# Where the probabilities of an attention kernel are split: before or after they are transposed

## The chip, the cores and the metric

The kernel runs on one core of a Trainium2 chip. The metric is the device time of one execution in microseconds (us). An engine is called here by its name or by the profile's short one: TensorE (PE; its weight loads are PEld), VectorE (DVE), ScalarE (ACT), GpSimd (POOL), SyncE (SP).

## The reference

A gated cross-attention and a gated feed-forward part follow each other. `x` and the context are 16 sequences of 256 rows and 512 columns; attention has 16 heads of 128 columns.

```python
q = (layernorm(x) @ Wq).reshape(b, sq, H, HD) * (1.0 / np.sqrt(HD))
k = (ctx @ Wk).reshape(b, skv, H, HD)
v = (ctx @ Wv).reshape(b, skv, H, HD)
scores = jnp.einsum('bqhd,bkhd->bhqk', q, k)
attn = jax.nn.softmax(scores, axis=-1)
y = jnp.einsum('bhqk,bkhd->bqhd', attn, v).reshape(b, sq, H * HD) @ Wo
x = x + jnp.tanh(g_xattn[0]) * y
# then: x + tanh(g_ffn) * a feed-forward of 2048 hidden columns with quantized weights and inputs
```

## The kernel before

All of the attention's matmuls are float32 products made of float16 halves. A value is split into a high half (its float16 rounding) and a low half (the rest, again as float16), and a product is the sum of three matmuls, `PAIRS = ((HI, HI), (HI, LO), (LO, HI))`. So each intermediate that goes into a matmul has to be split: ScalarE mostly writes the high half when it copies a bank out of PSUM, and VectorE the low one.

The attention runs over 256 steps, one for each head of each sequence (`n` counts them; `b` is the sequence, `k` the group of four heads, `i` the head in its group). Steps overlap over five heads. In step `n` TensorE issues, in this order and always in order:

1. the query projection of head `n` (12 matmuls, 256 columns wide, line 848),
2. the transposition of the probabilities of head `n-3` (`turn_probs`, line 885),
3. the scores of head `n-1` (6 matmuls, line 874),
4. the key projection of head `n` (12 matmuls),
5. the values, probabilities times V, of head `n-3` (6 matmuls, line 893).

After the fourth head of a group come 24 matmuls of 512 columns of the V projection (line 862). In the first group of a sequence the second step also transposes the next `x` (line 838), and the fourth, between scores and key projection, makes the output of the sequence before (`output`, 96 matmuls of 512 columns, line 904) and transposes the next context.

ScalarE in step `n`: the high half of queries and keys of `n-1` (line 466), the high half of O of `n-4` (line 470), the two exponentials of `n-2` with their sums (`softmax`, line 453), the copy of the transposed probabilities of `n-3` (`pt_copy`, line 461). VectorE in step `n`: the low half of queries and keys of `n-1` (line 701), the low half of O of `n-4` (line 707), the probabilities of `n-2` (`probabilities`: factor, reciprocal, two normalizations into float16, two low halves; lines 685 to 697), then the row maximum and its negative for `n-1` (lines 678 and 680), for which the exponentials of `n-1` wait. GpSimd has little to do there: once a sequence it takes the low half of `x` (line 339).

The probabilities thus go: `Pf` (float32, out of the exponential, two buffers), `Ps` (high and low halves, two buffers), eight transpositions of 128x128 float16 blocks into one PSUM bank that is read as float16 (`PTp16`), one copy of 128x1024 float16 to `PT`, from which the values read. Engines are tied by semaphores; the order on each engine is the order in which the code issues. In the last sequence ScalarE also sums the absolute feed-forward weights (`sum_abs`, line 511) in 12 of the 16 steps. Then follows the feed-forward part, lines 980 to 1464.

Of the kernel before, what the change touches and what calls it, by code (L numbers as in the profile page):

```python
# [26 lines left out]
P = 128  # L27
# [53 lines left out]
def attention(nc, sh, x, ctxt, gate, wq, wk, wv, wo, x1):  # L81
# [9 lines left out]
    LAG = 3  # L91
    SCALE = 1.0 / float(np.sqrt(HD))
    assert (NT, KT, NQ, LAG) == (2, 4, 4, 3) and S == 256 and D == 512 and sh.width == KT * HD_ALL == 2 * NT * HD_ALL

    with ExitStack() as ctx:
# [23 lines left out]
        Ps = sb("Ps", [P, 2, 2, NT, S], F16)  # L119
        PT = sb("PT", [P, 2, NT, S], F16)  # L120
        ident = sb("ident", [P, P], F16)
        wpart = sb("wpart", [P, 4, 4], F32)
# [20 lines left out]
        PTp16 = PTp[:, :].bitcast(F16)  # L143
# [9 lines left out]
        ident_zero, ident_done, power_done = sem("ident_zero"), sem("ident_done"), sem("power_done")  # L153
# [9 lines left out]
        ssc_done, rinv_done, p_hi, p_lo = sem("ssc_done"), sem("rinv_done"), sem("p_hi"), sem("p_lo")  # L163
        pt_done, pt_out, pv_done, o_hi, o_lo = (sem(n) for n in ("pt_done", "pt_out", "pv_done", "o_hi", "o_lo"))
# [154 lines left out]
        def _(pool):  # L319
# [6 lines left out]
                                    pattern=[[-1, P]], channel_multiplier=1).then_inc(ident_done, 1)  # L326
            pool.wait_ge(power_done, 2)
# [52 lines left out]
        def _(act):  # L380
# [19 lines left out]
            def weight_squares(j, c):  # L400

                n = ORDER[j]
                act.wait_ge(w_in[n][c], 16)
                if n == "q":
                    junk = Ps[:, :, :, :, :].rearrange("p b a t k -> p (b a t k)").bitcast(BF16)
                    act.wait_ge(wsq_done, CHUNKS * j + c)
                else:
                    junk = w_sb[n][:, HI, c * CW:(c + 1) * CW].bitcast(BF16)
                nc.scalar.activation(junk, w_f32[STAGE[n]][:, c * CW:(c + 1) * CW], ACT.Square, accum_out=wpart[:, j, c:c + 1]).then_inc(wsq_done, 1)
# [38 lines left out]
            def softmax(n, i):  # L448

                wait(act, nb_done, n + 1)  # L450
                wait(act, p_lo, n - 1)
# [6 lines left out]
            def pt_copy(n):  # L458
                wait(act, pt_done, n + 1)
                wait(act, pv_done, n)  # L460
                nc.scalar.activation(PT[:, :, :, :].rearrange("p a t q -> p (a t q)"), PTp16[:, :], ACT.Copy).then_inc(pt_out, 1)  # L461
# [78 lines left out]
        def _(dve):  # L540
# [141 lines left out]
            def probabilities(n, i):  # L682
# [6 lines left out]
                wait(dve, pt_done, n - 1)  # L689
                for t in range(NT):  # L690
                    last = nc.vector.tensor_scalar(Ps[:, i % 2, HI, t, :], Pf[:, i % 2, t, :], rinv[:, i % 2, t:t + 1], None, ALU.mult)
                last.then_inc(p_hi, 1)
                wait(dve, p_hi, n + 1)
                for t in range(NT):
                    last = nc.vector.scalar_tensor_tensor(Ps[:, i % 2, LO, t, :], Pf[:, i % 2, t, :], rinv[:, i % 2, t:t + 1],  # L695
                                                          Ps[:, i % 2, HI, t, :], ALU.mult, ALU.subtract)
                last.then_inc(p_lo, 1)
# [21 lines left out]
            def head_step(n, b, k, i, first_quad, with_v):  # L719
# [8 lines left out]
                if live(2):  # L728
                    probabilities(n - 2, i)
                if live(1):  # L730
# [66 lines left out]
            def finish():  # L797
                for lag in range(LAG + 1):
                    n = NALL + lag
                    o_low(n - 4, NH - 4 + lag)  # L800
                    if lag < 2:
                        probabilities(n - 2, n % 2)
                    if lag < 1:
# [25 lines left out]
        def _(pe):  # L829
# [48 lines left out]
            def turn_probs(n, i):  # L878
                wait(pe, p_lo, n + 1)
                wait(pe, pt_out, n)  # L880
                for part in (HI, LO):
                    for kt in range(NT):
                        for t in range(NT):
                            at = (part * NT + kt) * S + t * P
                            last = nc.tensor.transpose(PTp16[:, at:at + P], Ps[:, i % 2, part, t, kt * P:(kt + 1) * P], ident[:, :])  # L885
                last.then_inc(pt_done, 1)

            def values(n, h):
                wait(pe, pt_out, n + 1)
# [24 lines left out]
            pe.wait_ge(ident_done, 1)  # L914

# [578 lines left out]
```

## Time and profile before

| | us |
|---|---|
| three runs | 2416.97, 2417.05, 2422.82 |
| median | 2417.05 |
| span of the profiled execution | 2416.5 |
| TensorE busy in it | 2231.7 (92%) |
| VectorE busy | 1652.8 (68%) |
| ScalarE busy | 1315.7 (54%) |
| GpSimd busy | 366.5 (15%) |

The profile is one execution of the kernel; its span is from its first to its last instruction. The share of busy time says how long at least one instruction of an engine was in work. Matmuls overlap in the array, so one that is shown as 219 ns long may be followed by the next after a quarter of that. How much a group of them costs is read from the starts of it and of the group behind it. Some rows end in what the engine waited for before it, in brackets.

### The profile page before, as it was taken

What the parts mean: (1) busy time and instruction counts of PE and PEld (TensorE: products, weight loads), DVE (VectorE), ACT (ScalarE), POOL (GpSimd) and SP (SyncE); (2) the same over time, 40 slices, a digit from 0 to 9 for tenths busy, and PEclk for the clock granted to TensorE, in tenths of its full rate; (3) what the DMA queues carried; (4) which work ended last, traced back from release to release, by engine and by line L of the source; (5) the groups of instructions that cost most, each with busy time, mean ns of one, the idle gap of its engine ahead of it and who ended that gap; (6) DMA issues with size and microseconds to landing.
All of it is one profiled execution on the core that took longest, in us unless ns stands there. A gap on an engine that the chain in (4) does not pass through costs nothing. (4 is left out here: it accounts for less than half of the span.)

```text
span 2416.5 us, 54501 instructions
## 1 busy us (share of the span) xinstructions
PE 2231.7 (92%) x17216; PEld 1552.1 (64%) x17216; DVE 1652.8 (68%) x4064; ACT 1315.7 (54%) x2588; POOL 366.5 (15%) x392
## 2 busy tenths in 40 slices
PE   2279999999999999999999999999999968999997
PEld 1157686777777686867676867777776744444443
DVE  3477575766666675766665757666664768999996
ACT  4446363544445363545453635444453967777775
POOL 0100000000000000000000000000000017777774
PEclk9689999999999999999999999999999989999999
DMA  6210000000000101000000000000000640111110
GB/s 251 105 53 9 27 9 26 9 26 10 25 17 17 35 0 35 0 35 0 35 9 26 9 26 9 26 9 26 1 18 18 224 177 23 39 43 43 40 38 27
DMA packets 44986, 93.88 MB, mean 39 GB/s; under 512 B 2832, under 2 KB 2832, under 8 KB 43792
## 3 DMA queue, kind: packets, MB, share of 16 engines
q1 hardware_dynamic: 44944, 93.33, 11.0%
q8 instruction: 25, 0.41, 0.1%
q14 instruction: 17, 0.14, 0.0%
HBM read 76.55 MB, written 16.78 MB: 39 GB/s over the span
## 5 line engine op out<-in xcount | busy, mean ns | idle before, releaser
L848 PE MATMUL ps<-xcT,w_q 128*128 (+1 forms) x3072 | 378.4, 273 | 20.0 <-DVE w_q L633 20.0
L862 PE MATMUL ps<-w_v,xcT 128*128 (+1 forms) x1536 | 348.9, 384 | 34.8 <-DVE w_v L633 17.1
L848 PE MATMUL ps<-xcT,w_k 128*128 (+1 forms) x3072 | 380.7, 274 | 0.0
L466 ACT ACTIVATE QK<-ps 128x512 f16<-128x512 f32 x256 | 155.1, 606 | 361.5 <-PE ps L848 361.5
L848 PEld LDWEIGHTS ps<-xcT,w_q 128*128 (+1 forms) x3072 | 300.3, 98 | 68.6 <-issue 20.5
L904 PE MATMUL ps<-w_o,VO 128*128 128x512 f16 x1536 | 334.6, 379 | 1.9 <-DVE VO L707 1.9
L848 PEld LDWEIGHTS ps<-xcT,w_k 128*128 (+1 forms) x3072 | 301.7, 98 | 36.4
L453 ACT ACTIVATE Pf<-ps,nb_,bscl 128x256 f32<-128x256 f32 x512 | 286.0, 571 | 30.1 <-DVE nb_ L680 25.9
L862 PEld LDWEIGHTS ps<-w_v,xcT 128*128 (+1 forms) x1536 | 151.7, 99 | 209.2 <-issue 23.5
L461 ACT ACTIVATE PT<-ps 128x1024 f16<-128x1024 f16 x256 | 264.8, 1034 | 29.0 <-PE ps L885 27.5
L612 DVE SCALAR_TENSOR_TENSOR VO<-ps,VO 128x512 f32 (+1 forms) x128 | 88.1, 691 | 277.8 <-ACT VO L397 277.8
L904 PEld LDWEIGHTS ps<-w_o,VO 128*128 128x128 f16 x1536 | 150.2, 98 | 179.2 <-DVE VO L707 2.2
L695 DVE SCALAR_TENSOR_TENSOR Ps<-Pf,rinv,Ps 128x256 f16<-128x256 f32 x512 | 239.0, 508 | 9.0
L874 PE MATMUL ps<-QK 128*128 128x256 f16 x1536 | 211.2, 274 | 33.8 <-DVE QK L701 32.7
L397 ACT ACTIVATE VO<-ps 128x512 f32 (+1 forms) x128 | 76.1, 596 | 293.6 <-PE ps L862 293.6
L1425 PE MATMUL fps<-w_o,xT 128*128 128x512 bf16 x1024 | 233.2, 381 | 2.5 <-ACT xT L1191 1.5
L339 POOL TENSOR_TENSOR split<-xraw,split 128x512 f16<-128x512 f32 x32 | 40.7, 1290 | 1157.3 <-ACT split L386 1157.3
L893 PE MATMUL ps<-PT,VO 128*128 128x256 f16 x1536 | 210.2, 273 | 1.8 <-ACT PT L461 1.8
L701 DVE SCALAR_TENSOR_TENSOR QK<-ps,QK 128x512 f16<-128x512 f32 x256 | 175.7, 686 | 13.1 <-ACT QK L466 13.1
L1133 POOL TENSOR_TENSOR w_k<-hf,lnw 128x512 f32<-128x512 f32 x128 | 173.3, 1363 | 70.5 <-DVE hf L1285 70.5
L678 DVE TENSOR_REDUCE mx<-ps 128x2 f32<-128x512 f32 x256 | 175.0, 684 | 2.0 <-PE ps L874 1.5
L1425 PEld LDWEIGHTS fps<-w_o,xT 128*128 128x128 bf16 x1024 | 99.2, 98 | 117.3 <-issue 2.2
(138 smaller groups left out, 2903.4 us busy)
## 6 DMA issues: line engine op xcount, KB each, us to landing
xraw<-in_x_dram SPq DMA_DIRECT2D x16, 512.0 KB, 3.3
craw<-in_ctx_dram SPq DMA_DIRECT2D x16, 512.0 KB, 3.5
VO<-in_L_xattn_Wo_dram SPq DMA_DIRECT2D x8, 1024.0 KB, 6.9
resid<-in_x_dram SPq DMA_DIRECT2D x16, 512.0 KB, 3.4
x<-resid SPq DMA_DIRECT2D x16, 512.0 KB, 2.8
out_dram<-x1t SPq DMA_DIRECT2D x32, 256.0 KB, 2.0
x1t<-x SPq DMA_DIRECT2D x26, 256.0 KB, 2.7
w_o<-in_L_xattn_Wv_dram SPq DMA_DIRECT2D x4, 1024.0 KB, 12.0
```

The lines of the kernel that those rows point to most:

```text
L453: last = nc.scalar.activation(Pf[:, i % 2, t, :], Sp[i % 2][:, t * S:(t + 1) * S], ACT.Exp, bias=nb_[:, i % 2, t:t + 1], scale=bscl[:, 0:1 ...
L461: nc.scalar.activation(PT[:, :, :, :].rearrange("p a t q -> p (a t q)"), PTp16[:, :], ACT.Copy).then_inc(pt_out, 1)
L678: nc.vector.tensor_reduce(mx[:, i % 2, :], Sp[i % 2][:, :].rearrange("p (t k) -> p t k", t=NT), AX.X, ALU.max).then_inc(mx_done, 1)
L695: last = nc.vector.scalar_tensor_tensor(Ps[:, i % 2, LO, t, :], Pf[:, i % 2, t, :], rinv[:, i % 2, t:t + 1], Ps[:, i % 2, HI, t, :], ALU.m ...
L701: nc.vector.scalar_tensor_tensor(QK[:, i % 2, LO, :], QKp[i % 2][:, :], PROJ_SCALE, QK[:, i % 2, HI, :], ALU.mult, ALU.subtract).then_inc( ...
L848: last = nc.tensor.matmul(QKp[i % 2][:, side * S:(side + 1) * S], w[:, pw, kt, bass.ds(h * P, P)], xcT[:, bass.ds(par, 1), side, pm, kt, : ...
L862: last = nc.tensor.matmul(MISC[t][:, :], xcT[:, bass.ds(par, 1), 1, pm, kt, t * P:(t + 1) * P].rearrange("p a q -> p (a q)"), w_view["v"][ ...
L874: last = nc.tensor.matmul(Sp[i % 2][:, t * S:(t + 1) * S], QK[:, i % 2, pq, t * P:(t + 1) * P], QK[:, i % 2, pk, S:2 * S], start=((pq, pk) ...
L893: last = nc.tensor.matmul(Op[:, 0:S], V[:, pv, kt, bass.ds(h * P, P)], PT[:, pp, kt, :], start=(kt == 0 and (pv, pp) == PAIRS[0]), stop=(k ...
L904: last = nc.tensor.matmul(MISC[t][:, :], OT[:, h, po, t * P:(t + 1) * P], wo_view[:, pw, h, :], start=(h == 0 and (po, pw) == PAIRS[0]), s ...
L1133: nc.gpsimd.tensor_tensor(z[:, i, c * CH:(c + 1) * CH], hf[:, c % 2, :], lnw[:, c * CH:(c + 1) * CH], ALU.mult).then_inc(z_done, 1)
L1425: last = nc.tensor.matmul(bank[c % 2][:, :], xT[:, i, k, :], w[:, k, c * CH:(c + 1) * CH], start=(k == 0), stop=(k == KD - 1))
```

## The change

The normalization now writes float32 into `Pf` itself. TensorE transposes `Pf` as four 128x128 float32 blocks, with a float32 identity (`ident32`, which GpSimd copies from the float16 one at the start), and they fill the same bank. The split is made when the bank is left: ScalarE copies it to the high half of `PT` (128x512 float32 to float16), and VectorE then subtracts that from the bank for the low half (`pt_low`, issued in step `n` for head `n-3`, behind `probabilities` of `n-2`). Values and the next transposition wait for the low half (`pt_lo`), where they waited for ScalarE's copy (`pt_out`). The exponential of head `n` waits for the transposition of `n-2` (`pt_done`) instead of its low half. `Ps` is gone; a buffer `Wjunk` takes the unused outputs of a reduction at the start that went to it.

```diff
-        Ps = sb("Ps", [P, 2, 2, NT, S], F16)
+        Wjunk = sb("Wjunk", [P, CWIDTH], BF16)
+        ident32 = sb("ident32", [P, P], F32)
-        PTp16 = PTp[:, :].bitcast(F16)
...
+            pool.wait_ge(ident_done, 1)
+            nc.gpsimd.tensor_copy(ident32[:, :], ident[:, :]).then_inc(ident32_done, 1)
...
             def softmax(n, i):
                 wait(act, nb_done, n + 1)
-                wait(act, p_lo, n - 1)
+                wait(act, pt_done, n - 1)
...
             def pt_copy(n):
                 wait(act, pt_done, n + 1)
                 wait(act, pv_done, n)
-                nc.scalar.activation(PT[:, :, :, :].rearrange("p a t q -> p (a t q)"), PTp16[:, :], ACT.Copy).then_inc(pt_out, 1)
+                nc.scalar.activation(PT[:, HI, :, :].rearrange("p t q -> p (t q)"), PTp[:, :], ACT.Copy).then_inc(pt_hi, 1)
...
                 wait(dve, rinv_done, n + 1)
-                wait(dve, pt_done, n - 1)
-                for t in range(NT):
-                    last = nc.vector.tensor_scalar(Ps[:, i % 2, HI, t, :], Pf[:, i % 2, t, :], rinv[:, i % 2, t:t + 1], None, ALU.mult)
-                last.then_inc(p_hi, 1)
-                wait(dve, p_hi, n + 1)
-                for t in range(NT):
-                    last = nc.vector.scalar_tensor_tensor(Ps[:, i % 2, LO, t, :], Pf[:, i % 2, t, :], rinv[:, i % 2, t:t + 1],
-                                                          Ps[:, i % 2, HI, t, :], ALU.mult, ALU.subtract)
-                last.then_inc(p_lo, 1)
+                for t in range(NT):
+                    last = nc.vector.tensor_scalar(Pf[:, i % 2, t, :], Pf[:, i % 2, t, :], rinv[:, i % 2, t:t + 1], None, ALU.mult)
+                last.then_inc(p_norm, 1)
+
+            def pt_low(n):
+                wait(dve, pt_hi, n + 1)
+                nc.vector.tensor_tensor(PT[:, LO, :, :].rearrange("p t q -> p (t q)"), PTp[:, :],
+                                        PT[:, HI, :, :].rearrange("p t q -> p (t q)"), ALU.subtract).then_inc(pt_lo, 1)
...
                 if live(2):
                     probabilities(n - 2, i)
+                if live(3):
+                    pt_low(n - 3)
...
             def turn_probs(n, i):
-                wait(pe, p_lo, n + 1)
-                wait(pe, pt_out, n)
-                for part in (HI, LO):
-                    for kt in range(NT):
-                        for t in range(NT):
-                            at = (part * NT + kt) * S + t * P
-                            last = nc.tensor.transpose(PTp16[:, at:at + P], Ps[:, i % 2, part, t, kt * P:(kt + 1) * P], ident[:, :])
+                wait(pe, p_norm, n + 1)
+                wait(pe, pt_lo, n)
+                for kt in range(NT):
+                    for t in range(NT):
+                        at = kt * S + t * P
+                        last = nc.tensor.transpose(PTp[:, at:at + P], Pf[:, i % 2, t, kt * P:(kt + 1) * P], ident32[:, :])
                 last.then_inc(pt_done, 1)
...
             def values(n, h):
-                wait(pe, pt_out, n + 1)
+                wait(pe, pt_lo, n + 1)
```

On VectorE, in the first head of a later group (`Pf` and `Ps` are the probabilities, `rinv` the reciprocal of their sum, `mx` and `nb_` the row maximum and its negative), before:

```order
103 L685 TENSOR_SCALAR ssc<-ssum 128x2 [waits exp_done]
104 L687 RECIPROCAL rinv<-ssc 128x2 [waits ssc_done]
105 L691 TENSOR_SCALAR Ps<-Pf,rinv 128x256 [waits pt_done,rinv_done]
106 L691 TENSOR_SCALAR Ps<-Pf,rinv 128x256
107 L695 SCALAR_TENSOR_TENSOR Ps<-Pf,rinv,Ps 128x256 [waits p_hi]
108 L695 SCALAR_TENSOR_TENSOR Ps<-Pf,rinv,Ps 128x256
109 L678 TENSOR_REDUCE mx<-ps 128x2 [waits s_done]
110 L680 TENSOR_SCALAR nb_<-mx,bscl 128x2 [waits mx_done]
```

The same place now:

```order
100 L688 TENSOR_SCALAR ssc<-ssum 128x2 [waits exp_done]
101 L690 RECIPROCAL rinv<-ssc 128x2 [waits ssc_done]
102 L693 TENSOR_SCALAR Pf<-Pf,rinv 128x256 [waits rinv_done]
103 L693 TENSOR_SCALAR Pf<-Pf,rinv 128x256
104 L203 REGISTER_ALU
105 L698 TENSOR_TENSOR PT<-ps,PT 128x512 [waits pt_hi]
106 L681 TENSOR_REDUCE mx<-ps 128x2 [waits s_done]
107 L683 TENSOR_SCALAR nb_<-mx,bscl 128x2 [waits mx_done]
```

One subtraction of the head before, which waits for ScalarE's copy, stands where the two low halves of this head stood; the row maximum behind it waits its turn.

On TensorE, from the transposition to the values of the fourth head of the very first group (`ident` is the identity, `PT` the transposed probabilities, `VO` holds V), before:

```order
39 L885 MATMUL ps<-ident,Ps 128x128 [waits p_lo]
40 L885 MATMUL ps<-ident,Ps 128x128 x7
41 L874 MATMUL ps<-QK 128x256 [waits exp_done,qk_lo]
42 L874 MATMUL ps<-QK 128x256 x5
43 L838 MATMUL ps<-ident,split 128x128 [waits turned_out,split_hi,split_lo]
44 L838 MATMUL ps<-ident,split 128x128 x7
45 L848 MATMUL ps<-xcT,w_k 128x256 x12
46 L838 MATMUL ps<-ident,split 128x128 [waits turned_out,split_hi,split_lo]
47 L838 MATMUL ps<-ident,split 128x128 x7
48 L893 MATMUL ps<-PT,VO 128x256 [waits pt_out]
```

The same place now:

```order
39 L890 MATMUL ps<-ident,Pf 128x128 [waits p_norm]
40 L890 MATMUL ps<-ident,Pf 128x128 x3
41 L880 MATMUL ps<-QK 128x256 [waits exp_done,qk_lo]
42 L880 MATMUL ps<-QK 128x256 x5
43 L844 MATMUL ps<-ident,split 128x128 [waits turned_out,split_hi,split_lo]
44 L844 MATMUL ps<-ident,split 128x128 x7
45 L854 MATMUL ps<-xcT,w_k 128x256 x12
46 L844 MATMUL ps<-ident,split 128x128 [waits turned_out,split_hi,split_lo]
47 L844 MATMUL ps<-ident,split 128x128 x7
48 L898 MATMUL ps<-PT,VO 128x256 [waits pt_lo]
```

The order stands; eight transpositions have become four, and the values wait for another semaphore.

## Rows read from the trace of the kernel before

**Rows 1.** Stretches: length, busy us (instructions) by engine, granted clock, DMA share, GB/s
```profile
146.60:148.20 1.60, 1.59 (x9) 0.85 (x7) 1.60 (x3) 0.00 (x0) 0.00 (x0) 0.50 0.81 228
160.00:1842.60 1682.60, 1672.48 (x13739) 1245.03 (x13738) 1114.49 (x2883) 835.88 (x1852) 54.18 (x68) 1.00 0.05 17
```

**Rows 2.** Timeline, TensorE, a later group: start us, us, instruction
```profile
618.37 1.47 PE L848 MATMUL ps<-xcT,w_q 128*128 x12
619.68 0.61 PE L885 MATMUL ps<-ident,Ps 128*128 128x128 f16 x8
620.12 0.82 PE L874 MATMUL ps<-QK 128*128 128x256 f16 x6
...
622.09 0.82 PE L893 MATMUL ps<-PT,VO 128*128 128x256 f16 x6
622.74 1.47 PE L848 MATMUL ps<-xcT,w_q 128*128 x12
...
627.12 1.47 PE L848 MATMUL ps<-xcT,w_q 128*128 x12
```

**Rows 3.** Waits of TensorE, 140 to 1950: us in total, times, longest
```profile
PE ps L874 <- DVE QK L701: 12.9, 16, 2.1
```

**Rows 4.** Groups by form: count, busy us, mean ns, idle before
```profile
L461 ACT ACTIVATE PT<-ps 128x1024 f16<-128x1024 f16 x256 | 264.8, 1034 | 29.0 <-PE ps L885 27.5
...
L701 DVE SCALAR_TENSOR_TENSOR QK<-ps,QK 128x512 f16<-128x512 f32 x256 | 175.7, 686 | 13.1 <-ACT QK L466 13.1
...
L691 DVE TENSOR_SCALAR Ps<-Pf,rinv 128x256 f16<-128x256 f32 x512 | 157.8, 351 | 9.0
...
L466 ACT ACTIVATE QK<-ps 128x512 f16<-128x512 f32 x256 | 155.1, 606 | 361.5 <-PE ps L848 361.5
```

**Rows 5.** Timeline, VectorE, third head of that group
```profile
628.94 0.17 DVE L685 TENSOR_SCALAR ssc<-ssum 128x2 f32<-128x2 f32 x1 [0.43 <-ACT Pf L453]
...
629.34 0.62 DVE L691 TENSOR_SCALAR Ps<-Pf,rinv 128x256 f16<-128x256 f32 x2
629.99 0.88 DVE L695 SCALAR_TENSOR_TENSOR Ps<-Pf,rinv,Ps 128x256 f16<-128x256 f32 x2
```

**Rows 6.** Line 559, normalization of x in place: ns min/median/max
```profile
L559 DVE TENSOR_SCALAR xraw<-xraw,mv,rstd x32: 536/540/543, 24.2 to 1636.8; 128x512 f32<-128x512 f32 x32
```

**Rows 7.** Timeline, TensorE, the output of a sequence
```profile
589.61 20.88 PE L904 MATMUL ps<-w_o,VO 128*128 128x512 f16 x96
```

**Rows 8.** Timeline, first group of that sequence: TensorE, VectorE, GpSimd
```profile
576.59 1.47 PE L848 MATMUL ps<-xcT,w_q 128*128 x12
...
579.20 0.83 PE L874 MATMUL ps<-QK 128*128 128x256 f16 x6 [0.68 <-DVE QK L701]
...
582.72 1.47 PE L848 MATMUL ps<-xcT,w_q 128*128 x12
...
575.64 1.86 DVE L695 SCALAR_TENSOR_TENSOR Ps<-Pf,rinv,Ps 128x256 f16<-128x256 f32 x2
...
578.46 0.68 DVE L701 SCALAR_TENSOR_TENSOR QK<-ps,QK 128x512 f16<-128x512 f32 x1
...
576.07 2.45 POOL L339 TENSOR_TENSOR split<-xraw,split 128x512 f16<-128x512 f32 x2 [82.72 <-ACT split L386]
```

**Rows 9.** Timeline, ScalarE, first and third head of the group of rows 2
```profile
619.32 0.57 ACT L453 ACTIVATE Pf<-ps,nb_,bscl 128x256 f32<-128x256 f32 x1
...
627.43 0.38 ACT L470 ACTIVATE VO<-ps 128x256 f32 x1 [0.17 <-PE ps L893]
627.71 0.56 ACT L453 ACTIVATE Pf<-ps,nb_,bscl 128x256 f32<-128x256 f32 x1
```

**Rows 10.** Timeline, TensorE, last sequence
```profile
1882.83 1.47 PE L848 MATMUL ps<-xcT,w_q 128*128 128x256 f16 x12
...
1887.49 1.47 PE L848 MATMUL ps<-xcT,w_q 128*128 128x256 f16 x12
```

**Rows 11.** Line 893, weight loads of the values: ns min/median/max
```profile
L893 PEld LDWEIGHTS ps<-PT,VO x1536: 95/98/147, 146.6 to 1943.8; 128*128 x144, 128*128 128x128 f16 x48
```

More of the change, by code:

```diff
@@ L91, in attention @@
     LAG = 3
+    CWIDTH = 2048
     SCALE = 1.0 / float(np.sqrt(HD))
@@ L152, in attention @@
         gate_in, gate_tanh, konst_a, konst_done = sem("gate_in"), sem("gate_tanh"), sem("konst_a"), sem("konst_done")
-        ident_zero, ident_done, power_done = sem("ident_zero"), sem("ident_done"), sem("power_done")
+        ident_zero, ident_done, ident32_done, power_done = sem("ident_zero"), sem("ident_done"), sem("ident32_done"), sem("power_done")
         x_in, c_in, resid_in, x1_out = sem("x_in"), sem("c_in"), sem("resid_in"), sem("x1_out")
@@ L162, in attention @@
         s_done, mx_done, nb_done, exp_done = sem("s_done"), sem("mx_done"), sem("nb_done"), sem("exp_done")
-        ssc_done, rinv_done, p_hi, p_lo = sem("ssc_done"), sem("rinv_done"), sem("p_hi"), sem("p_lo")
-        pt_done, pt_out, pv_done, o_hi, o_lo = (sem(n) for n in ("pt_done", "pt_out", "pv_done", "o_hi", "o_lo"))
+        ssc_done, rinv_done, p_norm = sem("ssc_done"), sem("rinv_done"), sem("p_norm")
+        pt_done, pt_hi, pt_lo, pv_done, o_hi, o_lo = (sem(n) for n in ("pt_done", "pt_hi", "pt_lo", "pv_done", "o_hi", "o_lo"))
         y_done, y_out = sem("y_done"), sem("y_out")
@@ L404, in weight_squares @@
                 if n == "q":
-                    junk = Ps[:, :, :, :, :].rearrange("p b a t k -> p (b a t k)").bitcast(BF16)
+                    junk = Wjunk[:, :]
                     act.wait_ge(wsq_done, CHUNKS * j + c)
@@ L802, in finish @@
                         probabilities(n - 2, n % 2)
+                    if lag < 3:
+                        pt_low(n - 3)
                     if lag < 1:
@@ L914, in _ @@
             pe.wait_ge(ident_done, 1)
+            pe.wait_ge(ident32_done, 1)
             for t in range(NT):
```

## The prediction

> **What bounds the kernel now.** I first read the stretches of the span. From 160 to 1842.6 us (the attention loop) TensorE is busy for 1672.5 of 1682.6 us at the full clock, 1.00 [rows 1]. The timeline of TensorE then shows of what a head consists, by start times: query projection 618.37 to 619.68, the eight transposes to 620.12, scores and key projection to 622.09, values to 622.74 [rows 2]. That is 4.37 us a head with nothing idle, and 0.44 us of it are transposes: 8 at 55.6 ns each. The 219 ns that the groups give for one are its whole way through the array, not its share of time. So a shorter ScalarE or VectorE instruction gains nothing by itself; it must shorten TensorE's stream, or a wait of it. The chain that ended last lies behind 1950 us, in the feed-forward part, which the change leaves alone. The waits of TensorE in the loop are few: scores for QK from VectorE, 12.9 us in 16 waits [rows 3], nearly one for each sequence.
>
> One profiled execution gives the durations. Its span is 2416.5 us, the median of the runs 2417.05; so 0.6 us lie around it, which I leave as they are.
>
> **What each part costs on its engine, per head.**
> - ScalarE: the copy out of PSUM falls from 1.03 us (1024 wide) to 0.61 us, by the row of a 128x512 float32 to float16 copy [rows 4]: -0.43 us.
> - VectorE: the two low halves (0.88 us for both) go [rows 5]. The one subtraction of 128x512 that comes instead is of the shape of QK's low half, 686 ns [rows 4]. The two normalizations now write float32; 351 ns each before [rows 4]. An in-place float32 TENSOR_SCALAR of 512 columns takes 540 ns, far less than twice 351 [rows 6], so I keep 351.
> - TensorE: 8 transposes go (-0.44 us), 4 of float32 come. No float32 operand stands in any row of TensorE. Bounds by rows: from below 55.6 ns, as the float16 ones; from above 216 ns, the step of a 512-column matmul, (20.88 - 0.38) / 95 [rows 7], that is, four bytes moved in four passes. I take 55.6 ns, so 0.22 us for the four and -0.22 us a head. The reason is weak: a transposition moves words and needs no products of halves.
>
> The Trainium skill has two rules on this. "FP8 and Floating Point Precision", section TensorE Precision Notes, gives a true float32 product four passes; "TensorE: Matmul & The Clock Gate", section Terms, says that trn2's transpose mode is four times faster for float32. Together they make one pass, 55.6 ns here; the first alone would make the +98 us of rival C. No row of this case shows which.
>
> - GpSimd: one 128x128 copy before its first real work. Its subtraction of 128x512 takes 1.2 us (2.45 for two [rows 8]), so a quarter of that is 0.3 us. I take +0.5 us at the start, with nothing and 1.2 us as bounds; that engine leads to the first transposes, so no more than this is lost.
> - Nothing else moves; no DMA is touched.
>
> **The new wait.** Values no longer wait for ScalarE's copy but for VectorE's subtraction, which stands behind the normalization of the next head, which waits for that head's exponential. Behind the subtraction stand the row maximum, QK's low half and O's low half, for which the next exponential and scores wait; as the two low halves before it are gone, they come earlier than before (0.80 us against about 0.62). Take T as the start of a query projection.
>
> *First head of a group of four.* ScalarE first drains the V projection, so its exponential starts at 619.32, T+0.95 [rows 9]. The ready time: exponential to sum 1.23 (627.71 to 628.94), sum to normalization 0.40 (628.94 to 629.34), the two normalizations 0.54 (the second starts 0.27 after the first, 0.62 - 0.35), subtraction 0.69, hand-over to TensorE 0.06 (QK's low half ends at 579.14, scores start at 579.20 [rows 8]) [rows 5, 9]. Together T+3.87. Before, values start at T+3.72 (622.09). So this head is 0.15 to 0.17 us longer, not shorter: +0.16.
>
> *The other three.* The wait closes a ring: values 0.65 (622.09 to 622.74), to the O copy 0.31 (T at 627.12, 627.43), O copy to exponential 0.28, and from there as above 1.23 + 0.40 + 0.54 + 0.69 + 0.06 [rows 2, 5, 9]. That is 4.16 us; TensorE's own stream would be 4.37 - 0.22 = 4.15. I take 4.18, a hundredth for the hand-overs: -0.19 us each.
>
> So a group of four gains 3 x 0.19 - 0.16 = 0.41 us, where the transposes alone would give 0.89.
>
> *First group of a sequence.* In its second head, scores wait: by the steps of the head above the transposes are through 1.75 us after 576.59, at 578.35, but scores start at 579.20, 0.85 us later; the head takes 6.13 us (576.59 to 582.72). The cause is one row before: the low halves, which overlap GpSimd's splitting, take 1.86 instead of 0.88 us [rows 8]. They are gone, and the subtraction that follows there has started at about 575.5, before that overlap begins. So 0.85 + 0.22 = 1.07 us are gained. With +0.16 for the first head, -0.19 and, as xcT's copy is in VectorE's way, -0.15 for the last two: -1.25 us.
>
> *Sum.* A sequence: 3 x 0.41 + 1.25 = 2.48 us; 15 of them 37.2 us. In the last sequence ScalarE also sums the feed-forward weights, and 12 heads take 4.66 us each (1882.83 to 1887.49 [rows 10]) at ScalarE's pace; a copy shorter by 0.43 us makes 4.23: 12 x 0.43 = 5.2 us. Start +0.5. Together -41.9, from 2416.5 to 2374.6, plus the 0.6 around: 2375.2; I say 2376.
>
> **Rivals.**
> - *B, a float32 transpose costs 111 ns, as two float16 ones: the count halves, the time doesn't.* Against it: a float16 weight load takes 147 ns at half clock, where the very first values run (0.50), and 98 at full [rows 1, 11]. The 49 ns between are about the 53 that 128 columns take at 2.4 GHz, so the load already goes column by column, and only a load of half that rate would be in the way. Stream 4.37 as before; first heads +0.16 x 4, the wait of 0.85 gone: -0.21 a sequence, -3; the last sequence 12 x (4.66 - 4.38) = -3.4; +0.5. 2411 us.
>  The Trainium skill speaks for B ("TensorE: Matmul & The Clock Gate", sections Weight-path perf modes and LDWEIGHTS): the fast weight load is not for float32, and a plain one takes the columns over 1.2 GHz. An estimate by that page is 107 ns for each, 0.43 us for four, which is B again. The 49 ns above speak against a fast load being lost.
> - *C, four passes at 222 ns (slower than before).* The stream of a head becomes 4.37 + 0.44 = 4.82 us and hides every new wait; from above about 115 ns a transpose this decides alone. A sequence: 16 x 0.445 - 0.85 = +6.3, 15 of them 94; the last +3.7. 2515 us. For it: nothing in rows forbids it, and the kernel's float16 halves are there because float32 products are dear. Against it: a transposition has no products.
> - *E, the weight load of float32 is not drawn ahead.* Now it starts before the transposes end and costs nothing. If each pays 98 + 56 = 154 ns, four are 0.62 us, +0.17 a head: 15 x (16 x 0.17 - 0.85) = +28, the last -1.4. 2444 us.
> - *D, the ring becomes the bound.* If the float32 write makes a normalization as long as a low half (0.40 a piece, by 0.88 for two), the ring is 4.16 + 0.26 = 4.42, over the old 4.37, even with cheap transposes. First heads +0.42, others +0.05: 3 x 0.57 for the later groups, -0.3 for the first, +1.4 a sequence, 21 in all, less 3 in the last. 2435 us. Against it is the 540 ns row [rows 6].
>
> **Chances.** My forecast (one pass, ring at 4.18) 0.50; B 0.17; C 0.17; E 0.09; D 0.07. A measurement of this kernel tells about 0.3% (7 us) from no change. Faster: the forecast 0.50 and a third of B, 0.56. Same: the rest of B, 0.11. Slower: C, E, D, 0.33. The forecast's own range is 2362 to 2395: the start and the ring's hundredths below (4.15 for 4.18 on some 165 heads is 5 us, and the first head's 0.16 can be less), transposes of up to 80 ns and a subtraction 0.05 longer above. The range for 8 in 10 takes in B, D and E and leaves C out: 2362 to 2446.
>
> **What the profile after would show.** One pass: the first score matmul starts 0.22 us after the first transpose, and a head from the second on starts every 4.16 to 4.2 us. TensorE then shows a new wait of values for VectorE's subtraction, in all some 64 x 0.4 us in first heads and hundredths in others. The 16 waits of scores are gone. In the last sequence a head takes about 4.23 us. B would show 0.44 us between those starts, C 0.89, E 0.6. D would show normalizations over 400 ns. The forecast is wrong if a float32 transpose costs over 90 ns, or if the subtraction takes well over 0.69 us; if the first heads are not longer than before, the wait was mis-sized and the gain is larger.

## The result

The changed kernel takes 2429.3 us (median of 4 runs, 2423.83 to 2432.16) beside 2417.45 us for the kernel before (median of 4, 2416.97 to 2422.82): a ratio of 1.0039, 95% interval 1.0024 to 1.0055. It is 0.4% slower, some 12 us, where 41 us less were forecast. The profiled execution was the fastest of the four (2423.83 us, span 2421.9 us), so its span shows less of the difference than the medians do; the steps of the loop show it better.

TensorE's timeline after the change, in the same head as [rows 2] (start us, us, instruction):

```profile
617.45 1.47 PE L854 MATMUL ps<-xcT,w_q 128*128 x12
618.75 0.60 PE L890 MATMUL ps<-ident,Pf 128*128 128x128 f32 x4
619.19 0.82 PE L880 MATMUL ps<-QK 128*128 128x256 f16 x6
619.85 1.47 PE L854 MATMUL ps<-xcT,w_k 128*128 x12
621.41 0.83 PE L898 MATMUL ps<-PT,VO 128*128 128x256 f16 x6
```

From the first transposition to the first score matmul 0.44 us pass (618.75 to 619.19), as with eight float16 ones before (619.68 to 620.12). The granted clock is 1.00 here as there:

```profile
160.00:1842.60 1682.60, 1668.76 (x12660) 1223.39 (x12659) 1049.11 (x2616) 724.54 (x1828) 51.77 (x68) 1.00 0.05 17
```

So a float32 transposition costs 109 ns of TensorE's time, not the 55.6 that I took: half as many, each twice as dear. And values start 1.56 us after the key projection (619.85 to 621.41), where 12 matmuls take 1.31: they wait. The waits of TensorE in the loop (us in total, times, longest), to be held against [rows 3]:

```profile
PEld ps L898 <- issue: 23.6, 47, 1.4
...
PE ps L898 <- DVE PT L698: 11.6, 45, 1.1
...
PE ps L880 <- DVE QK L703: 2.5, 2, 1.8
```

The 16 waits of scores for QK (12.9 us) are down to 2, and 45 waits of values for the new subtraction stand in their place. The groups by form (count, busy us, mean ns, idle before):

```profile
L698 DVE TENSOR_TENSOR PT<-ps,PT 128x512 f16<-128x512 f32 x256 | 175.0, 683 | 10.4 <-ACT PT L464 10.3
L693 DVE TENSOR_SCALAR Pf<-Pf,rinv 128x256 f32<-128x256 f32 x512 | 157.7, 351 | 9.0
L890 PE MATMUL ps<-ident,Pf 128*128 128x128 f32 x1024 | 153.7, 273 | 0.0
L464 ACT ACTIVATE PT<-ps 128x512 f16<-128x512 f32 x256 | 153.2, 598 | 43.9 <-PE ps L890 43.6
L890 PEld LDWEIGHTS ps<-ident,Pf 128*128 128x128 f32 x1024 | 119.8, 141 | 3.0
```

Subtraction 683 ns, normalization 351, copy 598: the three durations that I had taken from other rows (686, 351, 606) hold. Where the loss lies is seen from the starts of the transpositions, head by head, over a whole sequence (sequence 7, counted from 0; us from one head's transpositions to the next's; the fourth column of a later group holds the V projection, that of the first group output and V projection):

| kernel | first group | second | third | fourth | sum |
|---|---|---|---|---|---|
| before | 4.38 6.12 4.38 31.27 | 4.38 4.38 4.37 9.56 | 4.38 4.37 4.38 9.56 | 4.37 4.38 4.38 9.55 | 114.21 |
| after | 4.72 5.52 4.37 31.19 | 4.63 4.37 4.36 9.63 | 4.81 4.37 4.36 9.65 | 4.81 4.37 4.37 9.64 | 115.17 |

So +0.34, +0.25, +0.43 and +0.44 us in the four first heads, 0.07 to 0.09 in the three steps of later groups that hold the V projection (V steps below), -0.60 in the second head, -0.08 in the output, -0.01 in ordinary heads: +0.96 us. Sequences 1 to 13 lose 12.0 us so, sequence 14 loses 0.6, and the last gains 1.6 (99.71 to 98.09): +11.0, against the 11.9 between the medians. A second trace of the changed kernel (after_again, below) gives +12.6, since its last sequence takes 99.48.

**Why first heads lose more than the 0.16 us forecast.** Here is the first head of the third group after the change: ScalarE, then VectorE, then TensorE.

```profile
640.72 0.60 ACT L400 ACTIVATE VO<-ps 128x512 f32 x1 [1.98 <-PE ps L868]
641.29 0.38 ACT L473 ACTIVATE VO<-ps 128x256 f32 x1
641.57 0.56 ACT L456 ACTIVATE Pf<-ps,nb_,bscl 128x256 f32<-128x256 f32 x1
...
642.80 0.17 DVE L688 TENSOR_SCALAR ssc<-ssum 128x2 f32<-128x2 f32 x1
643.20 0.62 DVE L693 TENSOR_SCALAR Pf<-Pf,rinv 128x256 f32<-128x256 f32 x2
643.73 0.68 DVE L698 TENSOR_TENSOR PT<-ps,PT 128x512 f16<-128x512 f32 x1
...
640.43 1.47 PE L854 MATMUL ps<-xcT,w_q 128*128 x12
644.58 0.83 PE L898 MATMUL ps<-PT,VO 128*128 128x256 f16 x6 [0.27 <-DVE PT L698]
```

The chain is the one that the prediction wrote down, and its steps 1.23, 0.40 and 0.53 us are as read from before. Two of its numbers are off. The exponential starts at T+1.14 (641.57 less 640.43), not T+0.95. That stood in the trace of before as well; I had read the second group, the only one where it is 0.95 (618.40 less 617.45 after the change, against T+1.15 and T+1.14 in the first and the fourth). In the third group of before:

```profile
642.19 0.56 ACT L453 ACTIVATE Pf<-ps,nb_,bscl 128x256 f32<-128x256 f32 x1
...
641.05 1.47 PE L848 MATMUL ps<-xcT,w_q 128*128 x12
```

And from the end of the subtraction (644.41) to the first value matmul pass 0.17 us, not 0.06. With both, the four first heads come out of the prediction's own formula: +0.16 + 0.10 = 0.26 in the second group (measured 0.25), 0.16 + 0.19 + 0.10 = 0.45 in the third and fourth (0.43, 0.44), and 0.16 + 0.19 = 0.35 in the first (0.34), where the hand-over is still 0.06 (a subtraction there ends at 580.27, and values start at 580.33).

**Why the second head gains 0.60 and not 1.07.** The same stretch as [rows 8], after: VectorE, GpSimd, TensorE.

```profile
574.97 0.68 DVE L698 TENSOR_TENSOR PT<-ps,PT 128x512 f16<-128x512 f32 x1
575.57 0.68 DVE L681 TENSOR_REDUCE mx<-ps 128x2 f32<-128x512 f32 x1
576.29 1.09 DVE L683 TENSOR_SCALAR nb_<-mx,bscl 128x2 f32<-128x2 f32 x1
...
575.09 2.28 POOL L342 TENSOR_TENSOR split<-xraw,split 128x512 f16<-128x512 f32 x2 [83.87 <-ACT split L389]
...
578.78 1.47 PE L854 MATMUL ps<-xcT,w_k 128*128 x12
580.33 0.83 PE L898 MATMUL ps<-PT,VO 128*128 128x256 f16 x6
```

The low halves that GpSimd held up are gone, but the next VectorE instruction in GpSimd's way is: a 128x2 one takes 1.09 us for 0.23. It ends at 577.38, with GpSimd's second subtraction (577.37); the exponential waits for it, and values come 0.24 us late (580.33, for 580.09 behind 1.31 us of key projection).

### The profile page after: what moved, and what is told of

Same layout as the page of the kernel before. It is cut to its first block and busy times, and to the rows that moved or that the text cites. A ratio compares the mean times of both kernels' runs of the same rounds, so it can differ in the third digit from the quotient of the medians.

```text
span 2421.9 us, 51944 instructions
## 1 busy us (share of the span) xinstructions
PE 2240.0 (92%) x16192; PEld 1540.8 (64%) x16192; DVE 1595.0 (66%) x3808; ACT 1206.7 (50%) x2588; POOL 364.5 (15%) x393
## 5 line engine op out<-in xcount | busy, mean ns | idle before, releaser
L698 DVE TENSOR_TENSOR PT<-ps,PT 128x512 f16<-128x512 f32 x256 | 175.0, 683 | 10.4 <-ACT PT L464 10.3
L898 PEld LDWEIGHTS ps<-PT,VO 128*128 (+1 forms) x1536 | 142.5, 98 | 53.5 <-issue 23.6
L464 ACT ACTIVATE PT<-ps 128x512 f16<-128x512 f32 x256 | 153.2, 598 | 43.9 <-PE ps L890 43.6
```

The source lines that it names most:

```text
L464: nc.scalar.activation(PT[:, HI, :, :].rearrange("p t q -> p (t q)"), PTp[:, :], ACT.Copy).then_inc(pt_hi, 1)
L698: nc.vector.tensor_tensor(PT[:, LO, :, :].rearrange("p t q -> p (t q)"), PTp[:, :], PT[:, HI, :, :].rearrange("p t q -> p (t q)"), ALU.sub ...
L898: last = nc.tensor.matmul(Op[:, 0:S], V[:, pv, kt, bass.ds(h * P, P)], PT[:, pp, kt, :], start=(kt == 0 and (pv, pp) == PAIRS[0]), stop=(k ...
```

## The experiments

All times are medians; ratios are to the kernel before on the same chip. Steps are read as in the table above, in sequence 7.

**after_again: the changed kernel once more.** 2428.86 us, ratio 1.0037 (1.0024 to 1.0051); a sequence takes 115.14 us. It serves as the base for what follows.

**swap: VectorE's low half ahead of the two normalizations, in every head.**

```diff
+                if low is not None:
+                    pt_low(low)
                 wait(dve, rinv_done, n + 1)
                 for t in range(NT):
...
-                    probabilities(n - 2, i)
-                if live(3):
-                    pt_low(n - 3)
+                    probabilities(n - 2, i, n - 3 if live(3) else None)
```

> Changed kernel, but VectorE takes the low half of head n-3 ahead of the two normalizations of head n-2, not behind them. Theory W: the first heads of a group (4.64 to 4.81 us for 4.37) are long because the subtraction stands behind the normalizations; it then ends some 0.25 us sooner in them, at about 3.7 us after the head's start for 3.72 needed, and a sequence falls from 115.13 to about 113.6 us: 2404 to 2408 us in all. Rival: the first heads are long because ScalarE's exponential comes late, and all behind it; then the copy of ScalarE, not the normalization, is what the subtraction waits for, the first heads stay over 4.6 us and the time within 5 us of the changed kernel's.

Measured: 2423.52 us, 1.0024 (1.0015 to 1.0033). Steps 4.63 6.29 4.37 31.72, then 4.37 4.36 4.37 9.55 in all later groups; 114.96 in all. Later groups lose the whole wait, V steps too, as theory W said, but its time (2404 to 2408 us) was missed. The first group gives most of the gain back: the normalization now stands beside GpSimd's work, and QK's low half and the scores behind it come late. (Why the output step takes 31.72 for 31.19 is left open.) In the swapped kernel's timeline:

```profile
573.10 2.42 DVE L695 TENSOR_SCALAR Pf<-Pf,rinv 128x256 f32<-128x256 f32 x2
...
577.03 0.83 PE L880 MATMUL ps<-QK 128*128 128x256 f16 x6 [0.80 <-DVE QK L705]
```

**early_exp: the exponential of a group's last head ahead of ScalarE's drain of the V projection.**

```diff
-                if live(2):
+                if live(2) and i > 0:
                     softmax(n - 2, i % 2)
...
                     qk_high(n, i)
+                    softmax(n - 1, 0)
                     if with_v:
```

> Changed kernel, but at the end of a group ScalarE makes the next exponential before it drains the V projection, not behind it. Everything in the first head of the next group can then start before TensorE does. Theory W (a wait of values for the chain exponential, normalization, subtraction): first heads 4.37 us, and with them the 0.07 us go that the V projection takes longer; a sequence about 113.5 us, 2402 to 2408 us in all. Rival (the first heads are long for a reason on TensorE, such as the weight load of float32): they stay at 4.64 to 4.81.

Measured: 2415.89 us, 0.9987 (0.9978 to 0.9996). Steps 4.43 5.52 4.37 31.19, 4.37 4.37 4.36 9.63, and in the last two groups 4.67 and 4.66 for the first head; 114.31. The time expected (2402 to 2408 us) was missed. In the second group the first head's wait goes entirely, so the exponential's late start is its cause; in the third and fourth group the factor then stands behind VectorE's own work for V and O, until 640.68, and 0.30 us stay. The V steps keep their 9.63, in the second group too, against the expectation.

**interleave: each float32 transposition between two 256-column score matmuls.**

```diff
+                        if between is not None:
+                            next(between, None)
                         last = nc.tensor.matmul(Sp[i % 2]..., QK..., QK...)
```

> Changed kernel, but each of the four float32 transpositions stands before one of the first four score matmuls, not all four before the scores. Theory L (the weight load of a float32 block is slow, 141 ns for 98, and sets the 109 ns step): behind a matmul of 256 columns the load is hidden, a transposition costs 55 ns, and from the first one to the key projection it takes 0.88 us for 1.09; the time falls by 20 to 45 us. Theory S (a float32 block streams through at half rate, as 256 columns; its record of 273 ns is that of a 256-column matmul): 1.09 us stay, and the time is within 4 us of the changed kernel's.

Measured: 2458.41 us, 1.0165 (1.0152 to 1.0179). Its TensorE timeline:

```profile
628.70 0.27 PE L894 MATMUL ps<-ident,Pf 128*128 128x128 f32 x1
628.80 0.27 PE L882 MATMUL ps<-QK 128*128 128x256 f16 x1
628.91 0.27 PE L894 MATMUL ps<-ident,Pf 128*128 128x128 f32 x1
629.02 0.27 PE L882 MATMUL ps<-QK 128*128 128x256 f16 x1
...
629.46 0.49 PE L882 MATMUL ps<-QK 128*128 128x256 f16 x3
629.79 1.47 PE L854 MATMUL ps<-xcT,w_k 128*128 x12
```

Four transpositions and six score matmuls take 1.09 us (628.70 to 629.79), as apart, 0.44 + 0.65. A load that took 109 ns would be covered by a score matmul of 109 ns, and the transposition would fall to 55; it stays at 109. Nor is it the next load: behind a transposition only a score matmul's float16 load is in work (628.91 to 629.02), and in the kernel before a float16 load fits into a step of 55.6. So the cost lies in the streaming of the float32 block, not in its weight load. The time was to stay within 4 us and missed that by far, as the new order has costs of its own: transpositions hold up scores (steps of 5.10 and 5.15 in the first group) and ordinary heads take 4.41, for a reason not looked into.

**stale_low: values don't wait for their own low half.**

```diff
-                nc.vector.tensor_tensor(PT[:, LO, :, :]..., PTp[:, :], ...
+                nc.vector.tensor_tensor(PTL[:, i % 2, :, :]..., PTp[:, :], ...
...
-                wait(pe, pt_lo, n + 1)
+                wait(pe, pt_hi, n + 1)
+                wait(pe, pt_lo, n)
```

> Left out: each head's values use the low half of the head before (of two alternating buffers), so TensorE waits there only for ScalarE's high half of its own head and for a subtraction that is long done. Theory W: the 0.26 to 0.44 us of the first heads of a group, and the 0.07 us of the V projection behind each group, are all the wait of values for VectorE's subtraction. Then the first heads of the later groups fall from 4.64 to 4.81 to 4.37 us, the steps with the V projection from 9.63 to 9.56, the first head of a sequence to 4.38, its second from 5.51 to 5.27, a sequence from 115.15 to about 113.2 us, and the kernel takes about 2402 us, faster than both. Rival: part of the longer first heads is something else (the float32 transposes behind a late normalization, or VectorE's port): they stay over 4.5 us, and the time over 2415 us.

Measured: 2400.96 us, 0.9931 (0.9916 to 0.9947). Steps 4.37 5.53 4.37 31.19, then 4.37 4.36 4.37 9.55 throughout; 113.40. Every first head and every V step falls as the theory says: both hang on the semaphore that values wait for. The second head does not (5.27 expected): GpSimd's hold is still there, and meets the scores instead of the values. In its VectorE and TensorE timeline:

```profile
571.66 1.10 DVE L684 TENSOR_SCALAR nb_<-mx,bscl 128x2 f32<-128x2 f32 x1
572.68 0.68 DVE L704 SCALAR_TENSOR_TENSOR QK<-ps,QK 128x512 f16<-128x512 f32 x1
...
572.71 0.60 PE L891 MATMUL ps<-ident,Pf 128*128 128x128 f32 x4
573.41 0.83 PE L881 MATMUL ps<-QK 128*128 128x256 f16 x6
```

The transpositions are through at 573.15, scores start at 573.41: 0.26 us.

**two_blocks: two float32 transpositions a head, so the stream that the prediction had assumed.**

```diff
-                    for t in range(NT):
+                    for t in range(NT if isinstance(n, int) and n < 2 else 1):
```

> Left out: from the third head of all on only two of the four 128x128 float32 blocks are transposed, the other two keep what stood in the bank. It gives TensorE the stream of the prediction's cheap transposes (4.37 - 0.22 = 4.15 us a head), so it tests the step on the ring of waits by itself. Theory P (only the transposes' price was wrong): a head that is not the first of its group takes 4.15 to 4.18 us, first heads about 4.6 to 4.8, as now, since their end is set by VectorE; a sequence about 112.6 us, the kernel about 2390 us. Theory R (the ring is longer than the 4.16 us that I summed, by the hand-over of 0.15 us for 0.06): the heads take 4.25 us with a wait of values in every head, a sequence about 113.7 us, the kernel about 2407 us.

Measured: 2412.66 us, 0.9975 (0.9965 to 0.9985). Steps 4.71 5.52 4.14 31.20, 4.63 4.26 4.26 9.63, 4.81 4.26 4.26 9.62, 4.81 4.26 4.25 9.65; 114.27. Theory R: in later groups the ring sets the pace at 4.26 us. Two heads of it, by exponential, subtraction and values:

```profile
626.09 0.56 ACT L456 ACTIVATE Pf<-ps,nb_,bscl 128x256 f32<-128x256 f32 x1
628.26 0.68 DVE L698 TENSOR_TENSOR PT<-ps,PT 128x512 f16<-128x512 f32 x1
629.10 0.83 PE L898 MATMUL ps<-PT,VO 128*128 128x256 f16 x6
630.07 0.38 ACT L473 ACTIVATE VO<-ps 128x256 f32 x1 [0.28 <-PE ps L898]
630.35 0.56 ACT L456 ACTIVATE Pf<-ps,nb_,bscl 128x256 f32<-128x256 f32 x1
```

Exponential to subtraction 2.17, subtraction 0.68, hand-over 0.16, values to O copy 0.97, to the next exponential 0.28: 4.26. The prediction's sum of 4.16 differs in the hand-over alone. In the first group, where it is 0.06, the third head does run at TensorE's 4.15 (4.14). The expectation for the sum (2407) was still low: the V steps stay at 9.63, though their stream is shorter by 0.22. That is so in sequences 1 to 13; in sequences 0 and 14 they take 9.39 and 9.40. Why was not resolved.

**thin_pool: GpSimd's subtraction of x on one column.**

```diff
-                    nc.gpsimd.tensor_tensor(split[:, t, LO, :], xraw[:, t, :], split[:, t, HI, :], ...
+                    c1 = D if isinstance(b, int) and b < 1 else 1
+                    nc.gpsimd.tensor_tensor(split[:, t, LO, 0:c1], xraw[:, t, 0:c1], ...
```

> Left out: from the second sequence on GpSimd's subtraction for the low half of x is done on 1 column instead of 512, so two instructions of about 1.2 us, once a sequence, become short. Theory G: the 1.09 us of VectorE's 128x2 instruction (0.23 us elsewhere) in the first group of a sequence come from their overlap with GpSimd's. Then that instruction falls to about 0.23 us, the exponential starts 0.8 us earlier, the second head of a sequence takes 5.27 us for 5.51, and the kernel about 15 x 0.24 = 3.6 us less than the changed kernel, 2425 us; no other head changes. Rival: the long instruction has another cause (a read of PSUM that waits for TensorE's write, say) and stays at 1.09 us, head and time with it.

Measured: 2424.87 us, 1.0024 (1.0014 to 1.0035). In its timeline the 128x2 instruction takes its usual time:

```profile
577.01 0.23 DVE L684 TENSOR_SCALAR nb_<-mx,bscl 128x2 f32<-128x2 f32 x1
```

The second head takes 5.26 us and no other changes (114.88 for the sequence). Theory G holds.

**hybrid: early_exp, and swap in all groups but the first.**

```diff
-                    probabilities(n - 2, i)
-                if live(3):
-                    pt_low(n - 3)
+                    ahead = live(3) and not quad0
+                    probabilities(n - 2, i, n - 3 if ahead else None)
+                    if live(3) and quad0:
+                        pt_low(n - 3)
```

> The whole computation. In the groups of a sequence other than the first, VectorE makes the low half of the transposed probabilities ahead of the two normalizations (between reciprocal and normalization), and ScalarE runs the exponential of the group's last head before it drains the V projection, as early_exp did; the first group keeps the changed kernel's order on VectorE. Theory: the reordering was good for +0.26 to +0.44 us in each first head of a later group and for the 0.07 us of the V projection, and lost only in the first group, where VectorE collides with GpSimd. Then all later groups take 4.37 4.37 4.37 9.55, the first 4.43 5.52 4.37 31.19, a sequence about 113.5 us, and the kernel 2403 to 2407 us, faster than both. Rival: the early subtraction delays the normalization, and with it the transposes, so first heads stay at 4.5 us or the others grow: 2412 to 2418 us, no better than early_exp.

Measured: 2400.70 us, 0.9926 (0.9912 to 0.9939). Steps 4.44 5.51 4.37 31.19, then 4.37 4.36 4.37 9.55 throughout; 113.45. That beats both kernels with the whole computation, and is what stale_low got by leaving the wait out. It is 2 us less than expected: the last sequence takes 96.74 us, where the changed kernel takes 98.09.

**pieces: hybrid, with GpSimd's two subtractions cut into eight.**

```diff
-                    nc.gpsimd.tensor_tensor(split[:, t, LO, :], xraw[:, t, :], ...
+                    for c in range(0, D, P):
+                        last = nc.gpsimd.tensor_tensor(split[:, t, LO, c:c + P], xraw[:, t, c:c + P], ...
+                    last.then_inc(split_lo, 1)
```

> Hybrid with one edit, the whole computation: GpSimd's two subtractions of 128x512 are eight of 128x128. Theory L: a VectorE instruction that overlaps a GpSimd one is held until that one ends, so the 128x2 instruction behind them (1.10 us for 0.23) is held for one short piece, 0.3 to 0.5 us: it takes 0.3 to 0.7 us, the second head of a sequence 5.27 to 5.35 us for 5.52, and the kernel 1 to 4 us less than hybrid. Theory S: VectorE is slowed in proportion while GpSimd works, or is held until its queue is empty: it takes 1 us or more as before, the second head 5.5 us or more, and the time is that of hybrid or above.

Measured: 2399.29 us, 0.9919 (0.9905 to 0.9932), the fastest of all, though its interval overlaps hybrid's. In its timeline, VectorE and GpSimd:

```profile
570.54 0.41 DVE L686 TENSOR_SCALAR nb_<-mx,bscl 128x2 f32<-128x2 f32 x1
...
569.33 3.13 POOL L343 TENSOR_TENSOR split<-xraw,split 128x128 f16<-128x128 f32 x8 [82.24 <-ACT split L391]
```

VectorE's instruction ends at 570.95 while GpSimd works until 572.46: it was held for one piece, not until GpSimd was done. The second head takes 5.26 us, a sequence 113.19.

**before_thin: the kernel before, with thin_pool's edit.**

> The kernel before with one edit: from the second sequence on GpSimd's subtraction for the low half of x is done on 1 column instead of 512 (the rest of that low half is left out). It tests the prediction's cause of the 0.85 us in a sequence's second head by itself. Theory G: the two low halves of the probabilities take 1.86 us there only because they overlap GpSimd's; then they take 0.88 us, the scores no longer wait, the second head takes 5.27 us for 6.12, a sequence 113.4 us for 114.2, and the kernel 2405 to 2407 us, below the kernel before and far below the changed one, with no transposition touched. Rival: the wait comes from the order on VectorE as a whole; the head stays over 5.8 us and the time over 2412 us.

Measured: 2404.26 us, 0.9944 (0.9929 to 0.9960). The second head falls from 6.12 to 5.27, the low halves there to 0.89 us, a sequence to 113.25. So the cause that the prediction gave for the 0.85 us is right, and the gain does not need the change.

**before_early: the kernel before, with early_exp's edit.**

> The kernel before with one edit, the whole computation: ScalarE runs the exponential of the last head of a group before it drains the V projection, as in early_exp and hybrid. Theory: there values wait only for ScalarE's copy, the first heads already take 4.37 us, and an earlier exponential gives nothing: every step stays within 0.05 us, in the last sequence too, and the time within 0.15% of the kernel before. So what hybrid gained belongs to the changed order of splitting and transposing. Rival: the order of ScalarE was worth something by itself (the second head of a sequence gets its probabilities earlier, before GpSimd's overlap): 6.12 falls under 5.6 us, and the time to about 2409 us.

Measured: 2411.90 us, 0.9977 (0.9968 to 0.9986). My theory missed: the second head falls from 6.12 to 5.84, a sequence to 113.94. First heads stay at 4.38, as expected, but with the normalization earlier, part of the overlap with GpSimd lies elsewhere (the low halves still take 1.85 us). The rival's direction is right, its size (under 5.6, 2409 us) is not.

**before_both: the kernel before, with the early exponential and the eight pieces.** The counterpart of pieces without the change.

> The kernel before with the two edits that are not of the transposition, the whole computation: the early exponential of before_early, and GpSimd's subtractions in eight pieces of 128x128 as in pieces. It is the counterpart of pieces without the change under study. Theory: both remedies work there as well; the low halves are held for at most one piece (1.85 us falls to 1.0 to 1.4), the second head of a sequence takes 5.27 to 5.4 us, a sequence 113.25 to 113.4, the last one stays at 99.7, and the kernel takes 2403 to 2407 us, so that of the 19 us that pieces is below the kernel before only some 4 to 5 belong to the changed transposition. Rival: without the changed order the pieces don't help, since four instructions of VectorE meet them instead of one: the second head stays over 5.6 us and the time over 2409 us.

Measured: 2407.00 us, 0.9949 (0.9936 to 0.9963). The low halves fall to 1.12 us:

```profile
573.84 1.12 DVE L698 SCALAR_TENSOR_TENSOR Ps<-Pf,rinv,Ps 128x256 f16<-128x256 f32 x2
```

The second head takes 5.27 us, a sequence 113.38, the last sequence 99.75. Against it pieces is 0.3% faster (0.9919 to 0.9949; the two intervals just fail to touch), about 7 us. Traces of the two show 3.4 us of them in the loop: 2.1 us in sequences 1 to 14 (mostly 113.20 for 113.35; the 113.38 of sequence 7 is before_both's longest), and 1.3 in the last one (98.43 for 99.75). In hybrid that one takes 96.74, which would make it 3.0. The two differ there in one step, 8.34 us in pieces and 6.62 in hybrid: in both, scores wait some 2.1 us in it, as ScalarE waits for a piece of the feed-forward weights, but in pieces TensorE's granted clock then falls from 1.00 to 0.50 (2.4 to 1.2 GHz). The stretch from 1865 to 1868 us in pieces, then in hybrid:

```profile
1865.00:1868.00 3.00, 3.00 (x17) 2.11 (x15) 1.90 (x6) 2.20 (x5) 0.00 (x0) 0.55 0.96 381
...
1865.00:1868.00 3.00, 3.00 (x30) 2.63 (x29) 2.55 (x7) 3.00 (x6) 0.00 (x0) 1.00 0.97 397
```

The same fall stands in seven of the ten traces of kernels with the float32 transposition, and in none of the four with the old one; where the step is otherwise the same it makes 8.15 to 8.47 us of 6.62 to 6.77. Whether the change brings it about was not tested. The two executions differ by another 4.1 us before sequence 1, but that start varies as much between traces (225.3 to 232.1 us). So once its wait is mended the changed transposition gains something, of which the loop shows 3.4 to 5.1 us.

## Why the prediction was wrong, point by point

- **The step that failed: "I take 55.6 ns".** The four transpositions were to shorten TensorE's stream by 0.22 us a head; they cost 109 ns each, and the stream stayed at 4.37 us. Both bounds (55.6 and 216) held the value; I chose the end next to the float16 row, with a reason that the text itself called weak. It carried the -0.19 us of nine heads of the later groups in every sequence. The prediction's own sign of being wrong (over 90 ns) came. Rival B had the right price. Its 111 ns, read as "two float16 ones", was given 0.17.
- **My argument against B was about the wrong thing.** It spoke of the weight load (147 and 98 ns in [rows 1, 11]). The load record of a float32 block is 141 ns, but interleave shows that it isn't what costs.
 The rule of the Trainium skill that I leaned on ("TensorE: Matmul & The Clock Gate", section Terms: the transpose mode of trn2 is four times faster for float32), taken with the four passes of "FP8 and Floating Point Precision", section TensorE Precision Notes, made 55.6 ns. The trace disagrees: 109 ns, a gain of two over four such passes, not four. The estimate of 107 ns by the plain weight load (sections Weight-path perf modes and LDWEIGHTS) has the right size, but interleave, where that load is covered, shows 109 ns still, so its mechanism isn't the one here.
- **First heads: right mechanism, mis-sized.** +0.16 was forecast; +0.25 to +0.44 came. Of it 0.19 us is the exponential's start, T+1.14 in three of four groups, a row of before that I had not looked at; 0.10 is the hand-over from VectorE to TensorE, 0.16 us in the later groups, which a loop counts, against 0.06 in the first group, which the code writes out. I took the latter and used it everywhere. A sequence was to pay 4 x 0.16 = 0.64 us for its first heads and paid 1.46, which is 12 us in all. With 4 us for the V steps and 4 for the second head (both below), B's 2411 becomes 2431; 2429 were measured.
- **The ring.** 4.16 was summed, 4.26 measured in later groups (two_blocks), by the same hand-over. In the changed kernel it lies under the stream of 4.37 and costs nothing. With the price that I had assumed it would have: two_blocks has that stream and takes 2412.7 us, not 2376. Of the 2.5 us a sequence between it and the forecast (114.27 for 111.73), the ring makes 0.5, the first heads 0.8, the V steps 0.8 and the second head 0.5. So the price was not the only miss: cheap transpositions would not have brought the forecast's time.
- **V steps, not in the sum.** 0.07 to 0.09 us in each of sequences 1 to 13. They are gone (9.55) in stale_low, swap and hybrid, where the semaphore that values wait for comes earlier, but also in sequences 0 and 14 of the changed kernel itself, which stand outside the loop over sequences. The values themselves start on time in these steps (657.68, 1.31 us behind the key projection at 656.37); it is the V projection that starts late (658.41), behind an "issue" wait of TensorE's load queue. That less can run ahead of a later semaphore would fit, but was not tested by itself.
- **Second head: the cause was right (before_thin), the remainder was missed.** 0.60 of 1.07 us came: 0.22 were the stream's, and 0.24 are GpSimd's hold on the next VectorE instruction. I had checked that the subtraction starts before the overlap, but not what stands behind it.
- **Right:** subtraction, normalization and copy to within 8 ns; rival D's longer float32 write did not come, nor E's, of loads that are not drawn ahead. The start cost nothing that can be seen. The last sequence was to gain 5.2 us and gained 1.6, since ScalarE's shorter copy meets a stream of 4.37 (B's 3.4), and first heads of up to 4.72; where the clock falls in it (after_again), it gained 0.2.

## What to carry to other kernels

At the full clock, count a float32 transposition of 128x128 as two float16 ones: splitting afterwards halves the number of transpositions, not their time, and what it saves lies on the engines beside TensorE. When a change puts a second engine's work between a copy and its consumer, take the ready time from the latest of all groups and the hand-over from the same kind of code, and put the new work ahead of what waits for something else, unless that pushes the rest into another engine's way: here the two changes of order in hybrid, on VectorE and ScalarE, were worth 28 us, from 2429 to 2401, and the VectorE one alone, in every group, only 5. An overlap with GpSimd doesn't vanish with the instruction that it slowed; the next one on VectorE inherits it.

## What the runs showed of the hardware

- A float32 transposition of 128x128 steps at 109 ns at the full clock (1.00 in this stretch, 2.4 GHz), a 256-column float16 matmul likewise at 109 (0.65 us for six), a float16 transposition at 55.6. Their records are 273, 273 and 219 ns.
- A 128x2 instruction of VectorE that reads the state buffer takes 0.23 us alone and 1.09 beside GpSimd's 128x512 subtraction, 0.41 beside a 128x128 one. The row maximum just ahead of it, which reads PSUM, takes its 0.68 us with GpSimd at work. The Trainium skill ("SBUF — State Buffer", section SBUF: two separate sides) calls the ports that VectorE and GpSimd share an exclusive lock, held for a whole instruction. The trace agrees: the wait ends with one GpSimd instruction, and shorter instructions made it shorter (1.10 to 0.41), at 0.85 us more of GpSimd's time (2.28 to 3.13).
- TensorE's granted clock fell from 1.00 to 0.50 for some 3 us in the last sequence of seven traces, behind a wait of about 2 us; in seven others a wait as long stands there with no fall.
- From VectorE's end to the start of a waiting TensorE 0.06 us pass in a sequence's first group, whose steps are written out, and 0.16 to 0.17 in the later ones, which a loop counts. That the numbers which TensorE's queue works out in the loop are the cause was only argued.
